# Softmax in two parts of four chunks with both slots, x normalised first, and router constants moved to a layer boundary

## The chip, the cores and the metric

The kernel runs on the 8 cores of one Trainium2 chip. Each core has TensorE (PE) for matrix products, VectorE (DVE), ScalarE (ACT), GpSimd (POOL) and SyncE (SP), which issues the DMAs. The metric is the device time in microseconds of the slowest core. All times below are of that kind; the profile is of one execution, on its slowest core, core 4.

## The reference

The input x is [128 sequences, 64 tokens, 256 features]. Four layers follow each other, each added to x:

```
x = x + L0(x)    attention, 16 heads of 64, given bias, a null key from cond, mask bk0, layer norm out
x = x + L1(x)    cosine attention: q and k l2-normalised and scaled, times 8,
                 bias from a small MLP over relative positions, mask bf1, layer norm out
x = x + L2(x)    8 experts, the top 2 chosen by a router on x and cond, plus a shared expert
x = x + L3(x)    attention as in L0, with its own weights
```

An attention layer is

```
xn   = layernorm(x, g_in)
q    = (xn @ Wq) in 16 heads ;  k, v = split(xn @ Wkv)   # one k and v for all heads
sim  = q @ [null_k, k]^T + [null_bias, bias], masked, causal
attn = softmax(sim)                                       # over 65 keys
out  = layernorm((attn @ [null_v, v]) @ Wo, g_out)
```

## The kernel before

The batch is split over the cores, 16 sequences of 64 tokens each; no data pass between cores. A core's x is 8 tiles of 128 rows (2 sequences). Work on an attention layer goes in two units of four tiles, so there are six units: (L0, g0), (L0, g1), (L1, g0), (L1, g1), then the experts, then (L3, g0), (L3, g1), and 24 tiles of attention, numbered 0 to 23 (tile = 4 * unit + t). Tiles 0 to 7 are L0, 8 to 15 are L1, 16 to 23 are L3.

Each engine has its own list of instructions, written out in a fixed order by the program; semaphores connect them, and no scheduler changes the order. What an engine does next is the next row of its list, and a waiting row holds up everything behind it.

A unit begins with its projections, called items: transposes of the normalised x (`xT`, two), `kv`, `q0` to `q7`, the transposes of keys or values (`kvt`, and in L1 `kT` between q4 and q5). In the first unit of L0 and of L3 the items of the next unit are spread over the steps of the tiles (`spread`); in all others they come at the end of the unit (`late`). Products are of three parts: a weight is split in a high and a low part by `prepare` (ScalarE the high one, L1063; VectorE the low one, L1641), and x is split in the same way (ScalarE L1113, VectorE `low_xT` L1780).

A tile's 16 heads are 8 chunks n (rows of 128 of the transposed queries, two heads each) by 2 slots s; head number slot * 8 + n. Scores lie as [128, 16, 64] in two PSUM banks. The softmax of a tile is done in two halves. Its pipeline, by engine:

- VectorE: in L1 `scaled` (L1844, times the query norms), `biased` (L1856, adds the bias), `top` (L1860, the maximum); later `total` (L1870, the sum) and `inverse` (L1873).
- GpSimd: `shift` (L1442, minus the maximum) and `normalise` (L1451, times the inverse, into pr, after a memset of the null column, L1437). It also takes the inverse square roots (`root`, L1459) for x, y, keys and the position norms, the causal selects of the biases (`bias_causal`, L1364) and some constants (`router_constants`).
- ScalarE: `exponentials` (L1170), the copy of the transposed probabilities (`take_probs`, L1175), of the values' output (`take_out`, L1149, into oT), and of the output product (`take_y`, L1157).
- TensorE, at step t: `scores(t)` (L764, behind the mask L757), `out_projection(t-2)` (L812) in four quarters, `probs_transposed(t-1)` (L776) and `values(t-1)` (L793) between them.

Behind the output product, VectorE takes the statistics of y (`y_begin`: L1733, L1736, L1756), centres it (L1757), and after GpSimd's root adds it to x and takes x's statistics for the next layer (`y_end`: L1746, L1774, L1775). `query_norms` (L1809 to L1816, 12 instructions) is the inverse norm of queries, from column sums that TensorE makes with `query_sums` (L739); `keys` (L1796 to L1802) scales the keys after their own root (`krn`).

In the start, ScalarE prepares kv's weights, then normalises x, while VectorE transposes the router's operands; TensorE makes 16 steps of warm-up (32 products), the router's transposes and the second warm-up of 4 steps. GpSimd makes the router's constants (`identb`, `lower`, `w3T`, `selE`).

## Time and profile before

| | us |
|---|---|
| median of 3 runs | 425.18 |
| lowest, highest | 424.14, 450.24 |
| profiled execution, its own time | 425.57 |
| span of core 4, the slowest | 423.8 |
| spans of the other cores | 418.3 to 422.5 |
| busy: TensorE | 382.4 (90%) |
| busy: VectorE | 283.5 (67%) |
| busy: ScalarE | 213.7 (50%) |
| busy: GpSimd | 175.9 (42%) |

The span is the time from the first to the last instruction on one core; 1.8 us of the profiled execution's time lie outside the span of the slowest core. The chain of work that ended last is 60% TensorE, 19% VectorE, 6% issue, 5% ScalarE and 5% GpSimd. A row of the timeline gives start, duration, engine and line, and in brackets the idle time ahead of it with what ended that. A row of busy time by stretch gives the stretch, its length, then busy us and number of instructions (x) of TensorE, TensorE's weight loads, VectorE, ScalarE and GpSimd, then the granted clock, the DMA share and GB/s. The granted clock is TensorE's, 1.00 for 2.4 GHz and 0.50 for 1.2 GHz.

### The profile page before, as it was taken

The numbers are of one execution on the slowest core, as the hardware profiler recorded it, in microseconds if no ns is written. First come the engines' busy times: TensorE is split into PE (matmuls) and PEld (weight loads), VectorE is DVE, ScalarE is ACT, GpSimd is POOL, SyncE is SP. The second block draws the span as 40 slices with busy tenths as digits, with TensorE's granted clock in tenths as the row PEclk, the third lists the DMA queues.
The fourth block names the chain that finished last, engine by engine and source line by source line (L and its number), as shares of the span: only waits on it lengthen the run. The fifth ranks groups of instructions, "written<-read, shape, count | busy, mean of one in ns | idle before, by whom it ended". The sixth has DMA issues, their size and how long they took to land.

```text
span 423.8 us, 9334 instructions; the slowest of 8 cores (418.3 to 423.8 us)
## 1 busy us (share of the span) xinstructions
PE 382.4 (90%) x3662; PEld 293.7 (69%) x3670; DVE 283.5 (67%) x636; ACT 213.7 (50%) x390; POOL 175.9 (42%) x256
## 2 busy tenths in 40 slices
PE   4598999999799887998898899999999989999984
PEld 4476766766577565766666688888888767767762
DVE  2636879999726899429878776766556343568763
ACT  1467475657244545865564325322525475665651
POOL 4646455656501565304773632200000213668851
PEclk9799999999898998999999999999999999999999
DMA  6650300230000008400000019000000000000020
GB/s 158 143 163 3 124 2 3 59 107 0 2 2 2 2 2 233 140 2 3 2 2 0 2 6 248 22 2 0 2 0 2 0 2 2 2 2 2 2 76 25
DMA packets 24788, 16.40 MB, mean 39 GB/s; under 512 B 10896, under 2 KB 23976, under 8 KB 24744
## 3 DMA queue, kind: packets, MB, share of 16 engines
q1 hardware_dynamic: 24744, 15.80, 14.2%
q8 instruction: 29, 0.48, 0.5%
q14 instruction: 15, 0.12, 0.1%
HBM read 14.74 MB, written 1.06 MB: 37 GB/s over the span
## 4 chain that ended last, share of the span: by engine, by line
PE 60%; DVE 19%; issue 6%; ACT 5%; POOL 5%; DMA 2%; SPq 1%; ACTq 0%; DVEq 0%; POOLq 0%
PE y_ps L812 10%; PE proj_ps L724 8%; PE pair_ps L724 8%; PE scores_ps L938 6%; PE pv_ps L968 4%; PE prT_ps L776 3%; PE y_ps L968 3%; PE pv_ps L938 3%; DVE sc L1856 3%; PE prT_ps L938 3%; PE pv_ps L793 3%; DVE den L1870 3%; POOL pr L1451 2%; ACT oT L1149 2%; DMA wo_late<-in_L_cond_wg 2%
## 5 line engine op out<-in xcount | busy, mean ns | idle before, releaser
L1442 POOL TENSOR_TENSOR sc<-sc,mx 128x520 f32<-128x520 f32 x48 | 51.2, 1067 | 103.0 <-DVE mx L1860 102.8
L812 PE MATMUL y_ps<-wo_late,oT 128*128 128x256 f32 x240 | 61.0, 390 | 3.2 <-ACT oT L1149 2.5
L1175 ACT ACTIVATE prT<-prT_ps 128x512 f32<-128x512 f32 x48 | 28.6, 596 | 67.9 <-PE prT_ps L776 67.9
L1451 POOL TENSOR_TENSOR pr<-sc,rc 128x512 f32<-128x512 f32 x48 | 51.5, 1073 | 0.0
L812 PEld LDWEIGHTS y_ps<-wo_late,oT 128*128 128x128 f32 x240 | 43.2, 194 | 9.2 <-ACT oT L1149 3.8
L776 PE MATMUL prT_ps<-ident,pr 128*128 128x128 f32 x192 | 30.9, 285 | 11.4 <-POOL pr L1451 11.4
L1870 DVE TENSOR_REDUCE den<-sc 128x8 f32<-128x520 f32 x48 | 32.8, 683 | 10.6 <-ACT sc L1170 10.6
L776 PEld LDWEIGHTS prT_ps<-ident,pr 128*128 128x128 f32 x192 | 22.3, 144 | 21.7 <-POOL pr L1451 15.6
L1860 DVE TENSOR_REDUCE mx<-sc 128x8 f32<-128x520 f32 x48 | 33.3, 694 | 5.1 <-DVE sc L1856 0.5
L1856 DVE TENSOR_TENSOR sc<-scores_ps,bias_late 128x512 f32<-128x512 f32 x32 | 22.0, 689 | 21.2 <-PE scores_ps L764 20.6
L812 PE MATMUL y_ps<-wo_early,oT 128*128 128x256 f32 x128 | 33.5, 399 | 1.1 <-ACT oT L1149 1.0
L1170 ACT ACTIVATE sc<-sc 128x520 f32<-128x520 f32 x48 | 30.4, 633 | 5.7 <-POOL sc L1442 5.5
L1459 POOL TENSOR_TENSOR rstd<-rs_in,minus_half 128x4 f32<-128x4 f32 (+2 forms) x12 | 10.1, 840 | 55.3 <-DVE rs_in L1692 45.1
L764 PEld LDWEIGHTS scores_ps<-kT,qT 64*64 64x64 f32 x1536 | 26.8, 135 | 6.7 <-issue 5.1
L812 PEld LDWEIGHTS y_ps<-wo_early,oT 128*128 128x128 f32 x128 | 23.8, 199 | 5.8 <-ACT oT L1149 1.0
L1125 ACT ACTIVATE qT<-pair_ps 128x512 f32<-128x512 f32 x28 | 16.7, 598 | 21.3 <-PE pair_ps L724 21.2
L764 PE MATMUL scores_ps<-kT,qT 64*64 64x64 f32 x1536 | 26.7, 218 | 0.0
L793 PE MATMUL pv_ps<-prT,vv 64*64 64x512 f32 x192 | 26.1, 615 | 0.1
L1297 ACT ACTIVATE hid_high<-qT 128x512 fp32r<-128x512 f32 x20 | 12.6, 630 | 26.9 <-PE y_ps L968 18.7
L1149 ACT ACTIVATE oT<-pv_ps,vectors_late 128x512 f32<-128x512 f32 x32 | 20.3, 684 | 6.6 <-PE pv_ps L793 6.4
L2007 DVE TENSOR_TENSOR hid_low<-qT,hid_high 128x512 fp32r<-128x512 f32 x20 | 15.2, 762 | 8.8 <-ACT hid_high L1297 8.6
L724 PE MATMUL pair_ps<-xT_even_high,wq_high 128*128 128x512 f32 x56 | 19.2, 424 | 1.2 <-ACT qT L1125 1.2
(363 smaller groups left out, 903.3 us busy)
## 6 DMA issues: line engine op xcount, KB each, us to landing
wq_landing<-in_L_cond_Wq SPq DMA_DIRECT2D x3, 1024.0 KB, 8.5
X<-in_x SPq DMA_DIRECT2D x4, 256.0 KB, 6.2
wo_early<-in_L_cond_Wo SPq DMA_DIRECT2D x1, 1024.0 KB, 9.2
wo_late<-in_L_cond_Wout SPq DMA_DIRECT2D x1, 1024.0 KB, 10.0
wo_early<-in_L_cond_w_down SPq DMA_DIRECT2D x1, 1024.0 KB, 7.0
wq_landing<-in_L_cond_w_gate SPq DMA_DIRECT2D x2, 512.0 KB, 9.4
qT<-in_L_cond_w_up SPq DMA_DIRECT2D x2, 512.0 KB, 8.8
wo_late<-in_L_cond_Wo SPq DMA_DIRECT2D x1, 1024.0 KB, 6.9
```

Source lines behind the costliest of these rows:

```text
L724: last = nc.tensor.matmul(out_bank, lhsT, rhs, start=(i == 0), stop=(i == len(steps) - 1))
L764: last = nc.tensor.matmul(scores_ps[b * S:(b + 1) * S, s * NP + n, :], qT[rows_of, par, n, t * P + b * S:t * P + (b + 1) * S], kT[rows_of, ...
L776: last = nc.tensor.transpose(prT_ps[:, n, :], pr[:, half * NP // 2 + n].rearrange("p s j -> p (s j)"), ident[:, :])
L793: last = nc.tensor.matmul(pv_ps[r * DH:(r + 1) * DH, b], vv[s * S:(s + 1) * S, u % 2, t, b, :], prT[s * S:(s + 1) * S, :, b * S:(b + 1) * ...
L812: last = nc.tensor.matmul(y_bank(tile), oT[:, tile % 2, n, :], w["wo"][:, n, :], start=(n == 0), stop=(n == NP - 1))
L938: last = nc.tensor.matmul(bank, lhsT, rhs, start=(n == 0), stop=(n == len(steps) - 1))
L1170: nc.scalar.activation(sc_of(tile)[:, heads, :], sc_of(tile)[:, heads, :], ACT.Exp).then_inc(exp_done, 1)
L1442: nc.gpsimd.tensor_tensor(sc_of(tile)[:, heads, :], sc_of(tile)[:, heads, :], mx[:, heads].unsqueeze(2).to_broadcast([P, HALF, S + 1]), AL ...
L1451: nc.gpsimd.tensor_tensor(pr[:, :, half, :], sc_of(tile)[:, heads, 0:S], rc[:, heads].unsqueeze(2).to_broadcast([P, HALF, S]), ALU.mult).t ...
L1856: tt(sc_of(tile)[:, heads, 0:S], scores_ps[:, heads, :], bias[:, heads, :], ALU.add).then_inc(scores_used, 1)
L1860: nc.vector.tensor_reduce(mx[:, heads], sc_of(tile)[:, heads, :], AX_X, ALU.max).then_inc(max_ready, 1)
L1870: own.add(nc.vector.tensor_reduce(den[:, heads], sc_of(tile)[:, heads, :], AX_X, ALU.add))
```

## The change

The change moves instructions on all engines and alters the shape of the softmax halves.

1. The start: ScalarE normalises x first and prepares the weights of kv and q behind the copies of xT; VectorE makes the low parts of xT first and the router's operands after the norm of the second x; TensorE makes the router's transposes behind q3 and its product behind q6, and the second warm-up has 14 steps. GpSimd's router constants go from the start to behind unit 1.
2. A half of the softmax was one slot with all 8 chunks and is now both slots with 4 chunks (`of_half`). `probs_transposed(tile, half)` waits for its own half of pr, not for both; `normalise` waits for the transposes of the same half of the tile before.
3. In L1, `exponentials(tile, 1)` on ScalarE goes ahead of `take_out(tile - 1)`.
4. On VectorE, the centring is a part of its own (`y_centre`) behind the first `sums`; `y_end` goes ahead of the second `sums` where the next layer needs x.
5. `query_norms(u, 1)` goes behind the first maximum, and TensorE's scores ahead of the last `query_sums`.
6. `prepare("L1", "q", 1)` on VectorE, for unit 2, goes from behind `y_end` to ahead of tile 7's sums.

The core of the diff:

```diff
-WARM_UP = (16, 4)
+WARM_UP = (16, 14)
...
+        def of_half(ap, half):
+
+            both = ap.rearrange("p (s n) -> p s n", s=2) if len(ap.shape) == 2 else ap.rearrange("p (s n) j -> p s n j", s=2)
+            return both[:, :, half * NP // 2:(half + 1) * NP // 2]
...
             def probs_transposed(tile, half):
-                if half == 0:
-                    pe.wait_ge(pr_ready, 2 * tile + 2)
+                pe.wait_ge(pr_ready, 2 * tile + half + 1)
...
+                scores(u, t)
                 if t == 0 and follows_late(u):
                     for n in range(NP - 2, NP):
                         query_sums(u, n)
-                scores(u, t)
...
             def exponentials(tile, half):
-                heads = slice(half * HALF, (half + 1) * HALF)
                 sa.wait_ge(shifted, 2 * tile + half + 1)
-                nc.scalar.activation(sc_of(tile)[:, heads, :], sc_of(tile)[:, heads, :], ACT.Exp).then_inc(exp_done, 1)
+                logits = of_half(sc_of(tile), half)
+                nc.scalar.activation(logits, logits, ACT.Exp).then_inc(exp_done, 1)
...
+                if cosine:
+                    exponentials(tile, 1)
                 place(4)
                 if behind >= 1:
                     for b in range(SEQ):
                         take_out(tile - 1, b)
-                if cosine:
-                    exponentials(tile, 1)
...
             def normalise(tile, half):
-                heads = slice(half * HALF, (half + 1) * HALF)
                 pool.wait_ge(rc_ready, 2 * tile + half + 1)
                 if tile:
-                    pool.wait_ge(prT_done, 2 * tile)
+                    pool.wait_ge(prT_done, 2 * (tile - 1) + half + 1)
...
             for u in range(MOE_AFTER):
                 unit(u)
+                if u == 1:
+                    router_constants()
...
+                if u == 1 and t == TPG - 1:
+                    prepare("L1", "q", 1)
...
+                elif finishes(u, t):
+                    in_turn(sums(tile, 0))
+                    y_centre(tile - 3)
+                    if needs_x(u, t):
+                        y_end(tile - 3)
+                    in_turn(sums(tile, 1))
```

GpSimd at the boundary of unit 1 and unit 2, between tile 7's `normalise` and the root of the key norms (krn). Before:

```order
L1451 TENSOR_TENSOR pr<-sc,rc 128x8x64
L1437 MEMSET sc 128x8 [waits prT_done,rc_ready]
L1451 TENSOR_TENSOR pr<-sc,rc 128x8x64
L1364 AFFINE_SELECT bias_late<-bias_late 64x1024 [waits bias_filled]
L1364 AFFINE_SELECT bias_late<-bias_late 64x1024 [waits pool_link]
L1459 TENSOR_TENSOR krn<-rs_in,minus_half 128x4 [waits square_ready,bias_ready]
```

After the change, in the same place (identb, lower, w3T and selE are the router's constants):

```order
L1458 TENSOR_TENSOR pr<-sc,rc 128x2x4x64
L1373 AFFINE_SELECT bias_late<-bias_late 64x1024 [waits bias_filled]
L1373 AFFINE_SELECT bias_late<-bias_late 64x1024 [waits pool_link]
L1373 AFFINE_SELECT identb<-identb 128x128 [waits bias_ready]
L1397 MEMSET lower 128x64 [waits pool_link]
L1373 AFFINE_SELECT lower<-lower 128x64 [waits pool_link]
L1400 MEMSET w3T_even 128x512 [waits pool_link]
L1400 MEMSET w3T_odd 128x512 [waits pool_link]
L1401 MEMSET selE 128x1024 [waits pool_link]
L1373 AFFINE_SELECT selE<-selE 128x1024 [waits pool_link] x3
L1467 TENSOR_TENSOR krn<-rs_in,minus_half 128x4 [waits square_ready,sel_ready]
```

Eight rows of constants now stand between the selects of the bias and the root of the key norms.

VectorE at the end of tile 7, from the low parts of xT to the first step on the keys of unit 2. Before:

```order
L1780 TENSOR_TENSOR xT_even_low<-pair_ps,xT_even_high 128x512 [waits xT_high]
L1870 TENSOR_REDUCE den<-sc 128x8 [waits exp_done]
L1873 RECIPROCAL rc<-den 128x8 [waits link]
L1870 TENSOR_REDUCE den<-sc 128x8 [waits exp_done,link]
L1873 RECIPROCAL rc<-den 128x8 [waits link]
L1746 SCALAR_TENSOR_TENSOR X<-y_sb,rstd,X 128x256 [waits y_centred,root_ready,link]
L1774 BN_STATS stats<-X 128x6 [waits link]
L1775 BN_AGGR mv<-stats 128x2 [waits link]
L1641 SCALAR_TENSOR_TENSOR wq_low<-wq_landing,vectors_late,wq_high 128x1024 [waits prep_high,w_proj_landed_L1]
L1659 SCALAR_TENSOR_TENSOR vectors_late<-vectors_late 128x64 [waits root_ready]
```

After:

```order
L1793 TENSOR_TENSOR xT_even_low<-pair_ps,xT_even_high 128x512 [waits xT_high]
L1650 SCALAR_TENSOR_TENSOR wq_low<-wq_landing,vectors_late,wq_high 128x1024 [waits prep_high,w_proj_landed_L1]
L1882 TENSOR_REDUCE den<-sc 128x2x4 [waits exp_done]
L1885 RECIPROCAL rc<-den 128x2x4 [waits link]
L1770 SCALAR_TENSOR_TENSOR y_sb<-y_sb,mv,vectors_early 128x256 [waits link]
L1755 SCALAR_TENSOR_TENSOR X<-y_sb,rstd,X 128x256 [waits root_ready,y_centred,link]
L1787 BN_STATS stats<-X 128x6 [waits link]
L1788 BN_AGGR mv<-stats 128x2 [waits link]
L1882 TENSOR_REDUCE den<-sc 128x2x4 [waits exp_done]
L1885 RECIPROCAL rc<-den 128x2x4 [waits link]
L1668 SCALAR_TENSOR_TENSOR vectors_late<-vectors_late 128x64 [waits root_ready,link]
```

wq_low has moved to the front of this stretch, and the second sum of the softmax to its end.

ScalarE in tiles 8 and 9, the first of L1: sc is the exponential, prT the transposed probabilities, oT the values' output. Before:

```order
L1170 ACTIVATE sc<-sc 128x520 [waits shifted]
L1157 ACTIVATE y_sb<-y_ps 128x256 [waits y_done]
L1149 ACTIVATE oT<-pv_ps,vectors_late 128x8x64 [waits pv_done,w_rest_landed_L1]
L1149 ACTIVATE oT<-pv_ps,vectors_late 128x8x64 [waits pv_done]
L1170 ACTIVATE sc<-sc 128x520 [waits shifted]
```

After:

```order
L1180 ACTIVATE sc<-sc 128x2x260 [waits shifted]
L1167 ACTIVATE y_sb<-y_ps 128x256 [waits y_done]
L1180 ACTIVATE sc<-sc 128x2x260 [waits shifted]
L1159 ACTIVATE oT<-pv_ps,vectors_late 128x8x64 [waits pv_done,w_rest_landed_L1]
L1159 ACTIVATE oT<-pv_ps,vectors_late 128x8x64 [waits pv_done]
```

The second exponential of the tile stood behind the two rows of oT and stands ahead of them now.

## Rows read from the trace of the kernel before

**Rows 1.** Busy time by stretch, core 4 (columns explained in the section on time and profile).

```profile
9.46:16.34 6.88, 2.59 (x21) 1.97 (x19) 3.45 (x9) 3.80 (x8) 6.13 (x10) 0.90 0.79 201
17.00:21.00 4.00, 4.00 (x15) 3.53 (x14) 3.99 (x7) 0.30 (x1) 1.46 (x4) 0.50 0.56 92
64.00:108.00 44.00, 40.36 (x528) 29.31 (x520) 41.49 (x94) 26.78 (x49) 27.89 (x38) 1.00 0.16 41
110.50:113.50 3.00, 3.00 (x9) 2.35 (x8) 2.08 (x6) 0.95 (x2) 0.93 (x2) 0.51 0.00 0
142.70:160.10 17.40, 14.02 (x200) 10.07 (x200) 16.33 (x36) 7.86 (x14) 10.18 (x14) 1.00 0.01 2
```

**Rows 2.** Timeline of the start: start us, us, engine, line, operation, tiles, [idle before <-releaser].

```profile
5.17 5.23 PE L621 MATMUL prT_ps<-ident 128*128 128x128 f32 x32 [5.17 <-DMA X<-in_x]
...
9.54 0.23 DVE L1703 SCALAR_TENSOR_TENSOR shift_x<-mv,rstd 128x4 f32<-128x4 f32 x1 [1.23 <-POOL rstd L1459]
...
12.54 0.69 ACT L1063 ACTIVATE wkv_high<-wkv_landing,vectors_early 128x128 fp32r<-128x128 f32 x2 [10.45 <-DMA vectors_early<-in_null_kv]
...
13.14 1.08 ACT L1095 ACTIVATE xn<-X,shift_x,rstd 128x256 f32<-128x256 f32 x2
...
13.48 0.17 PE L633 MATMUL y_ps<-ident,wo_late 16*64 16x16 f32 x1 [3.07 <-DMA wo_late<-in_L_cond_wg]
```

**Rows 3.** Chain that ended last, start of the program: start us, us, what.

```profile
19.09 2.56 PE proj_ps L724 x6
...
25.53 1.40 PE proj_ps L724 x6
...
33.93 0.34 PE scores_ps L757 x4
```

**Rows 4.** Waits of TensorE, 64 to 108 us: us in total, times, longest.

```profile
PE prT_ps L776 <- POOL pr L1451: 0.8, 2, 0.5
```

**Rows 5.** Timeline at the boundary L0 to L1, and the same selects in L0.

```profile
32.02 2.44 POOL L1364 TENSOR_SCALAR_AFFINE_SELECT bias_early<-bias_early 64x1024 f32<-64x1024 f32 x2
...
107.15 1.39 DVE L1641 SCALAR_TENSOR_TENSOR wq_low<-wq_landing,vectors_late,wq_high 128x1024 fp32r<-128x1024 f32 x1
...
107.41 3.42 POOL L1364 TENSOR_SCALAR_AFFINE_SELECT bias_late<-bias_late 64x1024 f32<-64x1024 f32 x2
...
108.46 1.16 DVE L1659 SCALAR_TENSOR_TENSOR vectors_late<-vectors_late 128x64 f32<-128x64 f32 x1
...
108.59 0.74 PE L724 MATMUL pair_ps<-xT_even_high,wq_low 128*128 128x512 f32 x2 [2.26 <-DVE wq_low L1641]
...
112.90 1.02 POOL L1459 TENSOR_TENSOR krn<-rs_in,minus_half 128x4 f32<-128x4 f32 x1 [2.07 <-DVE rs_in L1577]
...
121.26 0.60 PE L709 MATMUL pair_ps<-ident,xn 128*128 128x128 f32 x4
```

**Rows 6.** Timeline of tile 8, the first of L1.

```profile
129.89 0.41 PE L757 MATMUL scores_ps<-mask_rows_bf,seq_rows 64*64 64x512 bf16 x4
...
130.08 0.19 DVE L1809 TENSOR_SCALAR rs_in<-pv_ps 128x32 f32<-128x32 f32 x1 [3.55 <-PE pv_ps L739]
...
140.75 0.69 DVE L1870 TENSOR_REDUCE den<-sc 128x8 f32<-128x520 f32 x1 [1.37 <-ACT sc L1170]
```

**Rows 7.** Waits of TensorE, 130 to 232 us.

```profile
PE prT_ps L776 <- POOL pr L1451: 8.9, 7, 2.6
```

**Rows 8.** Waits of VectorE, 199 to 217 us (tiles 12 to 14).

```profile
DVE den L1870 <- ACT sc L1170: 1.3, 2, 0.8
```

**Rows 9.** Timeline of the tail.

```profile
407.32 1.27 ACT L1149 ACTIVATE oT<-pv_ps,vectors_late 128x512 f32<-128x512 f32 x2 [0.49 <-PE pv_ps L793]
...
408.95 0.66 PE L776 MATMUL prT_ps<-ident,pr 128*128 128x128 f32 x4 [1.67 <-POOL pr L1451]
```

**Rows 10.** Groups by line and form: busy us, mean ns | idle before.

```profile
L1844 DVE TENSOR_TENSOR scores_ps<-scores_ps,qr 128x512 f32<-128x512 f32 x16 | 11.0, 685 | 0.3 <-DVE qr L1816 0.2
...
L1856 DVE TENSOR_TENSOR sc<-scores_ps,bias_late 128x512 f32<-128x512 f32 x32 | 22.0, 689 | 21.2 <-PE scores_ps L764 20.6
```

90 lines of the change are left out of this document (46 added, 44 removed).

## The prediction

> **What bounds the kernel now.** I read the busy table first: TensorE is busy 90% of the span, VectorE 67%, and the chain of work that ended last is 60% TensorE and 19% VectorE. Averages say little here, so I went through the stretches, asking in each which wait ends last. The busy time by stretch [rows 1] shows five different situations. From 64 to 108 us (tiles 4 to 7) both TensorE and VectorE are busy over 90% of the time. From 142.7 to 160.1 (tiles 9 and 10, the cosine layer) VectorE is busy 16.33 of 17.40 us and TensorE only 14.02. In 17 to 21 and in 110.5 to 113.5 TensorE is busy throughout, but at a granted clock of 0.50 and 0.51, its 1.2 GHz level. So time can be won at the start, at the change from layer 0 to layer 1, in those L1 tiles that hold a wait, and at the tail; not where an engine is already full.
>
> **The start.** Before the change, ScalarE waits for null_kv and starts its weight preparation at 12.54, and only then normalises x (13.14 to 14.22), although VectorE had what that needs at 9.54; TensorE waits 3.07 us for the router's operands, until 13.48 [rows 2]. The chain then reads: 8 warm-up products to 19.09, kv in 2.56 us at the low clock where later groups of six take 1.40, the last q done at 33.93 [rows 3]. Now xn comes at about 9.8 to 10.9 (1.08 us), and the 8 transposes of it end 1.3 to 1.4 us later, near 12.3. 14 warm-up steps are 28 products; at 0.163 us each (5.23/32, [rows 2]) they end at 16.9. kv then starts at full clock, since TensorE has had work since 5.17 with short gaps, and takes 1.40: 18.3. The q groups follow in 12.3 us, as before (21.65 to 33.93), less 0.4 because the first two ran partly at the low clock (1.54 and 1.67 us instead of 1.40); the router's six small products add 0.4 and its waits at most 0.2: 30.8 instead of 33.9. **Gain 3.1 us.** Is something else late next? VectorE's weight preparation (kv 0.65, q 2.47) is done by 16 to 18 now that the router's operands (3.0 us of work there) come later; Pool's bias of L0 must be ready at about 31; it ended at 34.7, and 6.9 us of constants were ahead of it [rows 1], so it is ready near 29.8. Both covers are thin (1 to 2 us). Bounds: 1.5, if the DMA landings of wkv or the bias set the start after all, and 5, if the warm-up is not the limit.
>
> **Tiles 0 to 7.** Probabilities by half mean that the first transposes wait for one `normalise` instead of two. Where did TensorE wait for that? In 64 to 108 twice, 0.8 us together, 0.5 of it in the last tile [rows 4]. I take 0.3 for tile 4 (the tile 7 part goes into the boundary). Tiles 5 and 6 run with both engines full and give nothing. **Gain 0.3.**
>
> **The boundary L0 to L1, the one loss.** Before, TensorE waits 2.26 us for wq_low, whose preparation (1.39 us) starts on VectorE only at 107.15; after it the clock falls to 0.51 for 3 us [rows 1, 5]. Moving that preparation ahead of the sums removes the wait, but it pushes the second `sums` and so the last `normalise` of tile 7 back: wq_low 1.39, y_centre 0.76 and y_end 1.3 stand ahead of it now. On GpSimd the order then is pr(7,1), the two selects of bias_late, the router constants, and only then the root for the key norms. The selects began at 107.41, when pr(7,1) was done; now that is at 110.1. Selects of 2.5 (2.44 at 32.02, 3.42 here, where VectorE worked at their side [rows 5]) and constants of 6.9 (9.46 to 16.34 at the start) follow, and the root, 1.0, ends at 120.6 instead of 113.9; the four products of VectorE behind it end at 122.3, and before at 115.6. The kT transposes started at 121.26 [rows 5], so 5.7 us of slack are eaten and they start about 1.0 late. TensorE, which came to that place earlier, stands idle there for 3 to 4 us; before, 2.26 idle us were followed by 3 us at half clock. I charge that once more, 1.4 us. The 2.26 us that were won are absorbed in the idle time. **Loss 2.4 us.** Bounds: a gain of 3.5 (neither the key path nor the clock is late, and the wait of 2.26 is gone) and a loss of 4 (constants slower by a third).
>
> A row speaks against these constants beside VectorE's work: one product of 128x64 on VectorE took 1.16 us at 108.46, ending with GpSimd's select [rows 5]; such small ones take some 0.2 elsewhere in this kernel. The Trainium skill, page "SBUF — State Buffer", section "Who interferes with whom", says that the two engines share a port pair under an exclusive lock, so that a VectorE instruction with two SBUF inputs and a GpSimd one that reads SBUF wait for each other. The trace agrees in that row. By that rule the 6.9 us are a floor and the key path a microsecond or two later, which is rival 2 below.
>
> **Layer 1, unit 2.** (a) The norms of the last queries now come behind the first maximum, and the scores ahead of the last query sums. Before, scores start at 129.89, while VectorE waits 3.55 us and computes norms from 130.08 to 132.77 [rows 6]; all the while scores are complete from 131.3. Now scores start near 127.6, the first maximum runs beside the sums, and the norms come in the gap: the second maximum ends 1.1 earlier. (b) In tile 8 VectorE waits 1.37 us for exponential (8,1), which stood behind the values' output (1.27) on ScalarE [rows 6]; ahead of it, that wait goes: 1.35. (c) TensorE's waits for probabilities in L1 are 8.9 us, seven of them, up to 2.6 [rows 7]. They vanish by name, but in tiles 9 and 10 VectorE is full [rows 1], so nothing is won there; the waits move to the scores. (d) Tile 11: 0.5, since VectorE is then busy with the next unit's norm of x. **Gain 2.95.**
>
> **Unit 3.** The same order of norms gives 1.2; in tiles 13 and 14 VectorE waits 1.3 us in all for the exponential [rows 8], which goes. At the entry to the experts y_centre and y_end stand ahead of the second sums, which delays the copy that the router needs by 0.7 to 1. **Gain 1.5.** What `y_centre` and `y_end` themselves cost is as before; they only change place.
>
> **The experts, L3, the tail.** The expert stage is untouched but for a stricter wait on two chunks, long satisfied. L3's tiles are bound by TensorE. At the tail the transposes wait 1.67 us for the second half's probabilities, until 408.95; now they need only the first, but TensorE then meets the output product, which needs oT, done at 408.59 [rows 9]: 0.9 of the 1.67. **Gain 0.9.**
>
> **The new form of the softmax instructions.** Both slots of four chunks make every operand four-dimensional. One instruction has that form already: L1844 takes 685 ns where L1856, same size, plain form, takes 689 [rows 10]. I take 0. Bounds: 0 and the tenth that a longer row pattern could cost.
>
> **The sum.** 3.1 + 0.3 - 2.4 + 2.95 + 1.5 + 0.9 = 6.35 us. The profiled execution took 425.57 (span 423.8, 1.8 around it), so it would be 419.2; the median of the three runs is 0.4 lower: **418.8**, with 416.8 to 421 as its own range.
>
> **Rivals.** (1) *The boundary costs nothing* (0.25): the constants take their 6.1 busy us and not 6.9, and the clock stays up; the kT transposes are not late. For it: the slack was 5.7 us, GpSimd was busy for only 6.13 of the 6.88 us of its constants [rows 1], and tile 7 may give its second half sooner than I count, since its sums are a mere 0.9 us of work. Against it: the count above is 1 us over with the selects already at their quicker time. Time: 418.8 - 2.4 = 416.4, down to 414.6 if the start gives 5 as well. The Trainium skill, page "TensorE: Matmul & The Clock Gate", section "What's actually happening", says that an idle TensorE falls to half rate; the windows in rows 1 agree, and by it the idle time before kT is charged, as in my sum. (2) *The constants are slower in the new place* (0.17): the selects of bias_late took 3.42 there and 2.44 elsewhere, a ratio of 1.4; on 6.9 that is 2.7 more, all on the key path: 421.5. (3) *The order on ScalarE costs TensorE* (0.08): with the second exponential ahead, oT comes 0.63 later, and the output product waits for it; the 2.64 of unit 2 (b) and unit 3 turn into that wait: 421.4, and 422 with its repeats. (4) *Slower than before* (0.05): the strided form is dearer where VectorE is full. VectorE runs 8 such instructions in each of the 8 L1 tiles, 64 in all, and there it is the limit. From 0.10 us more on each (6.35/64), 15% of the 0.69, the gain is gone; at 0.25 more it is 418.8 + 16 = 434.8. For it: the inner rows are as short as before, 64 elements, but there is one more step between them. Against it: the row of L1844. The forecast keeps 0.45.
>
> **How the numbers follow.** The range holds the forecast, cases 2 and 3, and nearly all of 1: 414.6 to 423.6; case 4 and the far end of 1 are left out. A measurement of this kernel can tell about 2% from no change: below 416.7 is faster. That is case 1 and a little of the forecast's low end, 0.29; slower than 433.7 is a part of case 4, 0.03; the rest, 0.68, is within 2%.
>
> **What the profile after would show.** Start: ScalarE's first work is xn at about 9.8, kv at 16.9 with a granted clock near 1, the last q done at about 31, the first maximum at 32. Boundary: no wait for wq_low; instead a wait of TensorE for xn ahead of the kT transposes (line 709 before) of 3 to 4 us, with GpSimd's constants from 112.6 to 119.5 on the old time scale, and a low clock behind it. L1: no wait of VectorE for the exponential in tiles 8, 13 and 14; a period still of 8.6 in tiles 9 and 10, with TensorE now waiting for VectorE's other work. Tail: y_ps waits for oT. I would be wrong in the sign if the four-dimensional instructions showed 0.8 us instead of 0.69, and too low if GpSimd's constants took over 8 us.

## The result, and the profile after

The changed kernel takes 427.63 us, the median of five runs (426.65 to 428.53), beside 424.14 for the kernel before. The ratio is 1.0075 with a 95% interval of 1.0051 to 1.0098: slower by 3.5 us, where 6.4 us of gain were forecast. It is inside the 2% band, but it moved the other way, and it lies outside the range of 414.6 to 423.6. The 424.14 is the median of five executions of the kernel before in its usual state; the slow one (450.24, one die at a lower clock), which stood among the three of the table of time and profile, is left out here.

One point on reading first. The metric is the slowest of eight cores, and in this kernel the cores are not alike. Over all timed runs of the kernel before, the median core has a span of 421.1 and the slowest core of a run 422.4; over the five of the changed kernel these are 422.8 and 425.9. So 1.7 us of the loss are on the median core and 1.8 us are a wider spread. In the profiled execution of the changed kernel the slowest core is 6, with 424.9, and it loses its 2.8 us over the median at the start and in tiles 0 to 7. The tables therefore take, for each step of the program, the median of the eight cores of the profiled run, with the smallest and the largest in brackets. A step is measured between the starts of the scores (the mask product, L757 before, L766 after) of two tiles.

```
stretch (us)                        before                after          forecast
start to scores of tile 0           31.4 [30.4, 33.9]     28.6 [28.2, 29.8]   -3.1
tile 0 to tile 7                    60.9 [60.9, 61.1]     60.9 [60.9, 63.4]   -0.3
tile 7 to tile 10                   51.7 [49.7, 52.1]     55.6 [54.8, 58.2]   -0.05
tile 10 to tile 14                  58.9 [58.9, 60.1]     60.3 [59.5, 61.1]   -1.7
tile 14 to tile 16                 137.8 [137.8, 137.8]  136.0 [136.0, 136.1]  -0.3
tile 16 to tile 23                  56.6 [56.5, 56.6]     56.9 [56.9, 56.9]    0
tile 23 to the end                  23.7 [23.7, 23.8]     23.1 [23.0, 23.1]   -0.9
```

Here the forecast's terms are put to the stretch in which they fall: the loss of 2.4 at the boundary, 1.1 of the query norms and 1.35 of tile 8 make the third row; 0.5 of tile 11 and 1.2 of unit 3's norms the fourth, and the waits of tiles 13 and 14 less the entry to the experts the fifth. The seven rows add up to +0.4 measured and -6.35 forecast. Of that error of 6.75 us, 3.95 lie in the third row and 3.1 in the fourth; the fifth gives 1.5 back, and the start, the tiles 0 to 7, L3 and the tail add 0.24 to 0.3 each. The metric is off by 9.9 us, not 6.75: the rest lies in the spread of the cores and in the difference between the profiled execution and the timed ones.

The start came near the forecast in its size, but not by its parts. On core 4, from which the forecast was read, the scores of tile 0 begin at 28.7 instead of 33.9 (forecast 30.8), with 1.4 us of the gain from an earlier landing of x. On the median core the projection of kv starts 3.3 us earlier (forecast 1.8), since the 28 products of the warm-up take 0.12 us each and not 0.163, and from there to the scores it takes 0.4 us longer (forecast 1.2 shorter):

```profile
10.04 3.29 PE L630 MATMUL prT_ps<-ident 128*128 128x128 f32 x28
...
13.09 0.71 PE L733 MATMUL proj_ps<-xT_even_high,wkv_high 128*128 128x512 f32 x2
```

The rows from here on are of core 4 (span 421.8) where no other is named, the core of the rows before. Its busy time by stretch at the boundary, after:

```profile
98.00:103.50 5.50, 5.03 (x22) 3.73 (x22) 5.30 (x10) 3.24 (x6) 1.66 (x3) 1.00 0.01 3
103.50:106.00 2.50, 0.23 (x2) 0.09 (x1) 2.40 (x7) 1.12 (x2) 2.12 (x3) 1.00 0.00 0
106.00:109.00 3.00, 3.00 (x20) 2.07 (x20) 1.26 (x3) 0.58 (x2) 2.50 (x6) 0.58 0.00 0
109.00:112.00 3.00, 3.00 (x14) 2.09 (x12) 0.00 (x0) 0.54 (x2) 2.62 (x4) 0.50 0.00 0
112.00:115.00 3.00, 3.00 (x22) 2.49 (x22) 0.00 (x0) 1.11 (x2) 2.77 (x3) 0.50 0.00 0
115.00:118.00 3.00, 3.00 (x22) 1.85 (x21) 1.61 (x4) 1.12 (x2) 0.39 (x1) 0.72 0.00 0
```

TensorE stands nearly still from 103.5 to 106, and then works for 10 us at half clock, where before it was about 3 us [rows 1]. The timeline of the same core says what it waited for, and what stood in the way:

```profile
103.97 1.10 DVE L1669 SCALAR_TENSOR_TENSOR vectors_late<-vectors_late,krn 128x64 f32<-128x64 f32 x1
...
105.10 0.42 DVE L1802 COPY ksb<-proj_ps 128x256 f32<-128x256 f32 x1
105.44 0.41 DVE L1803 COPY v_sb<-proj_ps 128x256 f32<-128x256 f32 x1
...
105.91 0.77 PE L733 MATMUL proj_ps<-xT_even_high,wq_high 128*128 128x512 f32 x2 [2.27 <-DVE v_sb L1803]
...
118.66 0.60 PE L718 MATMUL pair_ps<-ident,xn 128*128 128x128 f32 x4
```

The wait of 2.26 us for wq_low [rows 5] has become one of 2.27 for the copies that free the projection bank (take_kv). These copies stand behind y_end, the second sums and the null key on VectorE, before and after the change; before, wq_low hid them. All eight cores wait 2.27 or 2.28 us for the copies. The null key's product (L1669) took 1.10 us beside GpSimd's last `normalise`, while its neighbour of the same size took 0.19, so up to 0.9 us of the copies' delay may come from there. The transposes of the keys (L718) were not waited for on this core: TensorE came late itself. On core 1, where the clock stayed up, it had both waits:

```profile
108.02 0.74 PE L733 MATMUL proj_ps<-xT_even_high,wq_high 128*128 128x512 f32 x2 [2.28 <-DVE v_sb L1803]
...
119.25 0.66 PE L718 MATMUL pair_ps<-ident,xn 128*128 128x128 f32 x4 [2.73 <-DVE xn L1815]
```

GpSimd's constants come next, on core 4 again:

```profile
104.94 2.43 POOL L1373 TENSOR_SCALAR_AFFINE_SELECT bias_late<-bias_late 64x1024 f32<-64x1024 f32 x2
107.52 0.29 POOL L1373 TENSOR_SCALAR_AFFINE_SELECT identb<-identb 128x128 bf16<-128x128 bf16 x1
...
110.71 3.57 POOL L1373 TENSOR_SCALAR_AFFINE_SELECT selE<-selE 128x1024 bf16<-128x1024 bf16 x3
114.36 1.03 POOL L1467 TENSOR_TENSOR krn<-rs_in,minus_half 128x4 f32<-128x4 f32 x1
```

They take 6.8 us from 107.52 to 114.3, as at the start [rows 1]; the forecast's length for them was right. VectorE, though, had nothing to do beside them: it waited 8.0 us for the root (krn).

In L1, the timeline of TensorE on core 4 for tiles 9 and 13 (start, duration, idle time ahead and what ended it):

```profile
134.14 0.41 PE L766 MATMUL scores_ps<-mask_rows_bf,seq_rows 64*64 64x512 bf16 x4 [0.62 <-DVE sc L1870]
...
137.90 3.78 PE L820 MATMUL y_ps<-wo_early,oT 128*128 128x256 f32 x8 [2.42 <-ACT oT L1159]
...
194.94 0.41 PE L766 MATMUL scores_ps<-mask_rows_bf,seq_rows 64*64 64x512 bf16 x4 [0.62 <-DVE sc L1870]
198.70 3.63 PE L820 MATMUL y_ps<-wo_late,oT 128*128 128x256 f32 x8 [2.41 <-ACT oT L1159]
...
207.40 1.99 PE L820 MATMUL y_ps<-wo_late,oT 128*128 128x256 f32 x8 [0.21 <-ACT oT L1159]
```

Eight products of the output take 1.99 us at full clock and 3.63 and 3.78 behind the two long waits. The waits of TensorE from 130 to 232 us changed their name, from the probabilities (8.9 us, [rows 7]) to oT:

```profile
PE y_ps L820 <- ACT oT L1159: 7.7, 5, 2.4
PE scores_ps L766 <- DVE sc L1870: 1.2, 2, 0.6
```

And VectorE's waits for the exponential, which the order was to remove (3.2 us from 128 to 220 before), are still there:

```profile
DVE den L1882 <- ACT sc L1180: 3.3, 2, 1.9
```

The four-dimensional forms cost nothing; the answer to [rows 10]:

```profile
L1870 DVE TENSOR_TENSOR sc<-scores_ps,bias_late 128x512 f32<-128x512 f32 x32 | 22.0, 689 | 22.1 <-PE scores_ps L773 20.1 <-POOL pr L1458 1.4
L1859 DVE TENSOR_TENSOR scores_ps<-scores_ps,qr 128x512 f32<-128x512 f32 x16 | 11.0, 686 | 6.2 <-PE scores_ps L773 6.1
```

### The profile page after: what moved, and what is told of

It is laid out like the page before. It is cut to its first block, busy times and chain, and to the rows that moved or that the text cites. A ratio compares the mean times of both kernels' runs of the same rounds, so it can differ in the third digit from the quotient of the medians.

```text
span 424.9 us, 9378 instructions; the slowest of 8 cores (421.7 to 424.9 us)
## 1 busy us (share of the span) xinstructions
PE 387.9 (91%) x3682; PEld 296.9 (70%) x3690; DVE 283.2 (67%) x636; ACT 213.4 (50%) x390; POOL 173.4 (41%) x256
## 4 chain that ended last, share of the span: by engine, by line
PE 52%; DVE 14%; issue 4%; ACT 3%; POOL 1%; ACTq 0%; DVEq 0%; POOLq 0%
PE y_ps L820 9%; PE proj_ps L733 6%; PE scores_ps L946 6%; PE pair_ps L733 6%; PE pv_ps L976 4%; PE y_ps L976 3%; PE pv_ps L946 3%; PE prT_ps L946 3%; PE prT_ps L784 2%; DVE sc L1870 2%; DVE scores_ps L1859 2%; PE pv_ps L801 2%; ACT oT L1159 2%; DVE den L1882 1%; PE y_ps L748 1%
## 5 line engine op out<-in xcount | busy, mean ns | idle before, releaser
L820 PE MATMUL y_ps<-wo_late,oT 128*128 128x256 f32 x240 | 63.0, 400 | 9.4 <-ACT oT L1159 7.0
L1185 ACT ACTIVATE prT<-prT_ps 128x512 f32<-128x512 f32 x48 | 28.6, 596 | 59.0 <-PE prT_ps L784 59.0
L1458 POOL TENSOR_TENSOR pr<-sc,rc 128x512 f32<-128x512 f32 x48 | 52.8, 1099 | 0.0
L820 PE MATMUL y_ps<-wo_early,oT 128*128 128x256 f32 x128 | 31.9, 385 | 3.6 <-ACT oT L1159 3.2
L820 PEld LDWEIGHTS y_ps<-wo_early,oT 128*128 128x128 f32 x128 | 22.7, 190 | 7.7 <-ACT oT L1159 3.2
L1135 ACT ACTIVATE qT<-proj_ps 128x512 f32<-128x512 f32 x20 | 11.9, 597 | 18.7 <-PE proj_ps L733 18.7
```

The lines of the kernel that those rows point to most:

```text
L820: last = nc.tensor.matmul(y_bank(tile), oT[:, tile % 2, n, :], w["wo"][:, n, :], start=(n == 0), stop=(n == NP - 1))
L1458: nc.gpsimd.tensor_tensor(pr[:, half * NP // 2:(half + 1) * NP // 2].rearrange("p n s j -> p s n j"), of_half(sc_of(tile), half)[:, :, :, ...
```

## The experiments

Ratios are to the kernel before, on the same chip. The stretches are medians of the eight cores, with the smallest and the largest where the cores differ.

**One thing undone or cured in the changed kernel.** The first four runs. e1 puts ScalarE's order in L1 back:

```diff
-                if cosine:
-                    exponentials(tile, 1)
                 place(4)
                 if behind >= 1:
                     for b in range(SEQ):
                         take_out(tile - 1, b)
+                if cosine:
+                    exponentials(tile, 1)
```

> The changed kernel with one thing undone: in L1 ScalarE copies the values' output (oT) ahead of the second exponential again, as before the change. Theory A (the order on ScalarE is the main loss): TensorE's wait for oT in 130 to 232 us, 7.7 us in five pieces up to 2.4, falls under 2 us; the low clock behind the first of them (0.5 for 138 to 142 in the changed kernel) goes on most cores; from the scores of tile 12 to those of tile 16 it is 153.5 us again instead of 155.6; in all 3 to 5 us faster than the changed kernel, 423 to 424. Theory B (the new halves themselves cost, ScalarE's order is innocent): within 1 us of the changed kernel, and tiles 12 to 16 stay at 155.6. Theory C (the waits only change their name): VectorE waits for the exponential by 1.4 us in tile 8 as before the change, and the time from tile 8 to tile 12 is that of before, 59.1 to 60.6.

Measured: 424.17, ratio 0.9991 (0.996 to 1.0022), 3.5 us under the changed kernel. Tile 10 to 14 takes 57.9 instead of 60.3, and TensorE's wait for oT is 0.9 us in all; the granted clock from 182 to 232 is 1.00 on all cores, 0.97 in the changed kernel. That is theory A. B falls. Of C one half holds: tiles 8 to 12 take 59.7, in its range, but VectorE does not wait for the exponential there.

e2 moves the two copies on VectorE at tile 7's end:

```diff
                 if u == NG:
                     null_key_end()
-                take_kv(u)
+                else:
+                    take_kv(u)
...
                     y_centre(tile - 3)
+                    if tile == NG * TPG - 1:
+                        take_kv(u + 1)
                     if needs_x(u, t):
```

> The changed kernel with one step of VectorE moved: at the end of tile 7 the two copies that take keys and values (take_kv) out of the projections stand behind y_centre and no longer behind y_end, the second sums and the null key. Theory A (the change turned TensorE's wait of 2.3 us for wq_low into one of 2.3 us for these copies, and the low clock of 10 us behind it is what the boundary costs): that wait goes, the granted clock stays near 1 in the 12 us behind it, and the time from the scores of tile 7 to those of tile 8 falls from 37.6 (median of the cores) to 33 or 34; in all 3 to 4 us faster than the changed kernel. Theory B (the forecast: the key norms' root behind the router's constants decides): then TensorE waits as long ahead of the transposes of the keys, the time from tile 7 to tile 8 falls by less than 1 us, and the clock falls there instead.

Measured: 431.84, ratio 1.0139 (0.9964 to 1.0314), too wide to rank against the changed kernel, and no gain: theory B. The wait for the copies is gone, and the next one stands there, for the keys behind the router's constants. The waits of TensorE on core 4, 88 to 130 us:

```profile
PE pair_ps L718 <- DVE xn L1815: 5.9, 1, 5.9
```

This is the wait that the forecast had named (3 to 4 us), hidden in the changed kernel by the one ahead of it. The clock falls behind it instead; tile 7 to 8 takes 36.8 [36.4, 38.6] instead of 37.5.

e3 has both edits.

> The changed kernel with both edits of the two runs ahead: oT ahead of the second exponential in L1, and the copies of keys and values early at the end of tile 7. If each cures its own loss, the gains add up: 6 to 8 us faster than the changed kernel, 420 to 421, and faster than the kernel before by about 1%. If both cure the same thing (one low clock in each run, wherever it falls), the sum is no more than the larger of the two.

Measured: 427.73, ratio 1.0078 (1.0043 to 1.0113). No sum of gains: the wait of 5.9 us is there, and tile 7 to 8 takes 36.4 to 40.4. L1's tiles 10 to 14 take 58.3.

e4 puts the router's constants back at the start (the call of router_constants behind the first root instead of behind unit 1).

> The changed kernel with the router's constants back at GpSimd's start, everything else as changed. By the forecast's term for the boundary, they stand in the key path there and cost 1 us and more at tile 8; the start would lose what their move gave. Theory A (they cost nothing at the boundary, since in the changed kernel keys are ready near 117 and TensorE comes to them at 118.7): the time from tile 7 to tile 8 stays within 0.3 us of 37.6. For the start: the bias of L0 is ready 6.9 us later, at about 31.5, while scores of tile 0 are ready at 30: the first step of tile 0 is 1.5 to 2 us later. In all 1 to 3 us slower than the changed kernel. Theory B (the forecast's): the boundary is 1 to 3 us shorter.

Measured: 425.94, ratio 1.0045 (1.0009 to 1.0081). That is 1.7 us under the changed kernel, with overlapping intervals, where 1 to 3 us more were expected; the median core is at 419.4 (422.8 in the changed kernel). The loss expected at the start was too high: 29.2 instead of 28.6, 0.6 us for 6.9 us of GpSimd's work. At the boundary both theories fall: the median of tile 7 to 8 is 31.5, 6 us under the changed kernel, and the cores part. All have the same wait for the copies, 2.28 us, and beside it none over 0.6. Busy time by stretch on core 0:

```profile
104.00:107.00 3.00, 0.80 (x3) 0.67 (x4) 2.90 (x7) 1.07 (x2) 2.68 (x4) 1.00 0.00 0
107.00:110.00 3.00, 3.00 (x28) 2.01 (x26) 1.62 (x5) 1.12 (x2) 1.68 (x2) 1.00 0.00 0
110.00:113.00 3.00, 3.00 (x40) 2.40 (x40) 0.57 (x2) 1.89 (x4) 0.00 (x0) 1.00 0.00 0
```

and on core 5 of the same execution:

```profile
104.00:107.00 3.00, 0.72 (x4) 0.24 (x3) 2.90 (x8) 1.12 (x2) 2.08 (x3) 1.00 0.00 0
107.00:110.00 3.00, 3.00 (x23) 2.23 (x24) 1.66 (x4) 1.12 (x2) 2.28 (x3) 0.70 0.00 0
110.00:113.00 3.00, 3.00 (x14) 1.96 (x15) 1.25 (x4) 0.33 (x1) 0.00 (x0) 0.50 0.00 0
113.00:116.00 3.00, 3.00 (x18) 2.32 (x16) 0.00 (x0) 0.79 (x2) 0.00 (x0) 0.50 0.00 0
116.00:119.00 3.00, 3.00 (x20) 1.77 (x19) 0.00 (x0) 1.12 (x2) 0.00 (x0) 0.50 0.00 0
119.00:122.00 3.00, 3.00 (x8) 1.66 (x7) 0.00 (x0) 0.01 (x1) 0.00 (x0) 0.52 0.03 5
```

Five cores go from tile 7 to tile 8 in 31.5 us, one in 32.9 (its clock is low for about 3 us), two in 37.6 (low for some 14 us). One and the same wait costs 0, 1.4 or 6 us more, by how long the clock is low behind it. In the profiled run of the changed kernel the clock fell right behind the copies' wait on six cores, for 10 to 14 us; core 3 fell later, behind the wait for the keys, for 7 us, and took 37.5; core 1 did not fall, waited 2.7 us for the keys as well, and took 33.9. The constants beside the wait do not decide it: in the changed kernel, e1, e9 and e15, where they run beside it, the clock falls right behind it on 14 of 32 cores, and here, where they don't, on three of eight. That the slowest core of the changed kernel is further from the median has more than one cause: in the profiled execution it is the start, in the other four the slowest core is among those of the lowest mean clock (0.967 to 0.972, others up to 0.994).

The Trainium skill, page "TensorE: Matmul & The Clock Gate", section "What's actually happening", says that the rate follows how busy the engine has been recently and that the point of its change varies from run to run. The second agrees as far as it goes: here two cores of one execution differ, even in whether the clock falls. The first is not borne out on core 5, which is busy 3.00 of 3.00 us at 0.50 from 110 to 119; the measurement decides.

e5 has all three edits.

> The changed kernel with three edits: oT ahead of the second exponential in L1, the copies of keys and values early at the end of tile 7, and the router's constants back at GpSimd's start. Theory A (the boundary has two waits one behind the other, first the copies, 2.3 us, then the keys behind the router's constants, 5.9 us in the run with the copies early; either one can bring the low clock): with both causes gone TensorE waits under 1 us in all there, the granted clock stays at 1 on all cores, and the time from the scores of tile 7 to those of tile 8 is 29 to 30 us on all cores (31.5 with the 2.3 us wait at full clock). In all 412 to 415, 2.5% faster than before. Theory B (the low clock comes in any case, by the power or the load of the chip): the time from tile 7 to tile 8 stays spread over 31 to 38.

Measured: 416.09, ratio 0.9809 (0.9781 to 0.9837). Theory A: tile 7 to 8 takes 29.0 on all eight cores, and no core's mean clock is under 0.993. With the wait for the copies at full clock (e4) the same stretch took 31.5: the wait itself costs 2.5 us, and with the low clock 8.6. The time lies 1 us above the expectation. In the profiled execution (417.25) one core lost 4.1 us between tile 0 and tile 2 (below); the others have no trace.

**One part of the change alone, in the kernel before.** e6 is the kernel before with ScalarE's new order in L1.

> The kernel before with one part of the change: in L1 the second exponential ahead of oT on ScalarE. Theory A (this order by itself loses): TensorE waits for oT 1 to 2.5 us in most L1 tiles, the time from the scores of tile 12 to those of tile 16 grows from 153.5 by 2 us or more, 2 to 5 us slower than before. Theory B (the forecast: VectorE's waits for the exponential, 1.4 us in tile 8 and 1.3 in tiles 13 and 14, go and TensorE has slack): 2 to 3 us faster. Theory C (only together with the halves does it lose, because the values wait for the second half only then): within 1 us of before.

Measured: 422.14, ratio 0.9951 (0.9933 to 0.997): it gains 2 us. TensorE has the same wait for oT, 2.38 us in tile 13, at full clock:

```profile
192.00:196.00 4.00, 1.88 (x76) 1.18 (x68) 3.79 (x9) 2.49 (x5) 2.42 (x5) 1.00 0.03 6
196.00:200.00 4.00, 3.74 (x21) 3.22 (x22) 3.69 (x8) 2.15 (x4) 3.46 (x5) 1.00 0.00 0
```

The same place in the changed kernel, with the wait of 0.62 us for the score banks 3.8 us ahead of it:

```profile
194.90:198.70 3.80, 1.34 (x69) 1.14 (x69) 3.57 (x10) 1.85 (x4) 2.93 (x6) 0.99 0.01 4
198.70:202.00 3.30, 3.30 (x8) 2.67 (x9) 3.03 (x5) 1.28 (x2) 2.67 (x3) 0.50 0.00 0
```

So the order on ScalarE is a gain alone and a loss in the whole change. The time and VectorE's waits for the exponential, which are gone, are B's; that TensorE has slack is not borne out, as the wait for oT shows.

e7 is the kernel before with the new start, the constants staying at GpSimd's start.

> The kernel before with the new start alone (x normalised first, weights behind it, 14 warm-up steps, the router's operands late), the router's constants staying at GpSimd's start. If the start is worth what the forecast says, the scores of tile 0 begin 2.5 to 3 us earlier (median of the cores 28.5 to 29 instead of 31.4), and the rest of the program is as before, tile 7 to tile 8 in 34 to 35: 421 to 422. If the bias of L0, behind the constants, is late, the first scores wait and tile 2 gains 1 us or less.

Measured: 421.69, ratio 0.9937 (0.9912 to 0.9962). The time is as expected. The scores of tile 0 begin at 29.6, 1.8 earlier, where 2.5 to 3 were expected; the rest is as before.

e8 is the kernel before with the new halves.

> The kernel before with the new halves alone (both slots of four chunks, each transposed as soon as it is ready), every order as before. If the strided forms cost nothing, the instructions of the softmax take 0.69 us on VectorE and 1.07 on GpSimd as before; the tail, from the scores of tile 23 to the end, falls from 23.75 to 23.1; tiles 12 to 16 take 153.5 or up to 0.6 less. In all 0.5 to 1.5 us faster. If they cost, 64 instructions by 0.1 us show it in L1: 3 us slower or more from tile 8 to tile 16.

Measured: 424.93, ratio 1.0013 (0.9999 to 1.0026), no difference, where 0.5 to 1.5 us of gain were expected. The tail is 0.64 shorter, L3's tiles 16 to 23 are 0.3 longer, and L1's tiles 10 to 14 take 59.3 instead of 58.9. The forms are as fast as before.

**What meets ScalarE's order in the change.** e9 takes back the place of the query norms (VectorE) and of the scores (TensorE), in tiles 8 and 12 alone:

```diff
+                if t == 0 and follows_late(u):
+                    for n in range(NP - 2, NP):
+                        query_sums(u, n)
                 scores(u, t)
-                if t == 0 and follows_late(u):
-                    for n in range(NP - 2, NP):
-                        query_sums(u, n)
...
+                if t == 0 and UNITS[u][0] == "L1":
+                    query_norms(u, 1)
...
-                if t == 0 and UNITS[u][0] == "L1":
-                    query_norms(u, 1)
```

> The changed kernel with one thing undone: in tiles 8 and 12 the query norms stand ahead of the first maximum on VectorE again, and TensorE's last query sums ahead of the scores; the second exponential stays ahead of oT. Theory A (the early scores put TensorE 2 us ahead of VectorE, so that its wait of 0.6 us for the score banks and the one of 2.4 us for oT fall into the same 4 us, and the clock falls there; each alone does not do it): the wait of 2.4 for oT stays, but without the 0.6 ahead of it, the clock stays at 1.00 in 180 to 232, tiles 12 to 16 take 152.3 (155.6 in the changed kernel), tiles 8 to 12 take 59.1; 3 to 4 us faster than the changed kernel, as in the run with oT first. Theory B (oT behind the exponential brings the low clock whatever stands ahead of it, once the halves are new): tiles 12 to 16 stay above 154.5.

Measured: 424.06, ratio 0.9996 (0.9987 to 1.0006), 3.6 us under the changed kernel. Tiles 8 to 12 take 59.1 and tiles 12 to 16 take 151.8 on all cores, 155.6 in the changed kernel. The times are those of theory A, but not all of its steps. On five cores the clock still falls once, in tile 12 (0.59 from 190 to 194 on core 4), where TensorE is ahead of VectorE; it costs nothing, and on those cores the wait for oT in tile 13 is 0.75 us or less. On the other three it is 2.11, with the clock at 1.00.

That the two waits close together bring the fall is consistent with the traces and not shown in full. In tile 13 the pair has the clock fall on all 16 cores of the changed kernel and e4, and a single wait of 2.1 to 2.5 us there on none of 14 cores (e6, e9, e10). But the same pair in tile 9 has it fall on four of eight cores in the changed kernel and three of eight in e4, and in the kernel before a single wait, the 2.26 us for wq_low, does so on six of eight. Why the clock falls in one place and not in another stays open.

**The versions that the runs point to.** e10 has the copies early, the constants behind the root of the key norms, norms back; e11 is e10 with y_centre ahead of the sums and y_end behind them; e12 is e5 with the constants behind the root.

> The version that the runs point to: the changed kernel with the copies of keys and values early at the end of tile 7, the router's constants on GpSimd behind the root of unit 2's key norms (it was idle there for 13.9 us), and the norms of queries as before the change; the second exponential stays ahead of oT. If each part gives what it gave alone: 29 us from tile 7 to tile 8, 59.1 from 8 to 12, 152.3 from 12 to 16, and 0.5 less at the start than with the constants there: 413.5 to 415, 2.5% faster than before. If the constants' new place delays the first softmax of L1, tile 8 to tile 12 is over 60.

> The version that the runs point to, but with the centring of y ahead of the sums and y_end behind both, as before the change (in the tiles that do not end a unit's third step). The forecast gave the move of y_end nothing but a loss at the entry to the experts (0.7 to 1). If that is right, this is 0.5 to 1 us faster than with the change's order, all of it between tile 12 and tile 16; if the move of y_end is what spares VectorE a wait in L1, tiles 8 to 12 take 0.5 us more.

> The changed kernel with the copies of keys and values early, the router's constants behind the root of the key norms, and oT first in L1, with the early scores of the change kept. It differs from the run with the constants at the start by their place alone: if they delay the first scores of L0 there, the scores of tile 0 begin 0.5 us earlier here and the rest is the same, 415.5; tile 7 to tile 8 in 29 us. If TensorE's wait for the keys comes back, since the constants run beside VectorE's key products, it is 1 us longer at tile 8.

Measured: 416.49 (ratio 0.9819, 0.9798 to 0.9839), 416.04 (0.9809, 0.9773 to 0.9845) and 416.24 (0.9809, 0.977 to 0.9848): one result within their intervals, about 2% faster than before and all above what was expected. e10 takes 30.8 from tile 7 to tile 8, where 29 was expected, as the scores of tile 8 stand behind the query sums again. Tile 7 to 16 takes 242.7, 241.8 and 241.8 (before 248.6, changed 252.7). In e12 the scores of tile 0 begin at 28.8, 0.4 earlier than in e5, tile 7 to 8 takes 29.0, and the wait for the keys is not back. The move of y_end costs 1.1 us between tiles 8 and 12 (59.7 in e10, 58.6 in e11) and nothing from 12 to 16; both cases of e11's expectation had it otherwise. In e12 the constants run beside VectorE's work on the keys and the norms, and take 6.8 us again (109.5 to 116.3). It is VectorE that pays: a product L1827 took 0.96 us, where it takes 0.19 otherwise:

```profile
112.70 3.58 POOL L1373 TENSOR_SCALAR_AFFINE_SELECT selE<-selE 128x1024 bf16<-128x1024 bf16 x3
...
115.36 0.96 DVE L1827 TENSOR_TENSOR rs_a<-rs_b 128x32 f32<-128x32 f32 x1
...
116.81 0.19 DVE L1827 TENSOR_TENSOR rs_a<-rs_b 128x32 f32<-128x32 f32 x1
```

The median core is at 411.4 to 412.4 and the slowest at 414.4 to 414.8 in the three.

**The spread at the start.** In six of the eleven profiled executions with the new start one or two cores lose 1.5 to 5 us between tile 0 and tile 2 (with the old start once, core 0 of e16). VectorE on core 4 of e11:

```profile
31.39 0.15 DVE L1611 CAST wo_late<-wo_late 128x1 f32<-128x1 int32 x1 [4.06 <-DMA wo_late<-in_L_cond_null_attn_bias]
```

The first scores queue behind the operands of the position MLP. In the changed kernel cores 1 and 6 wait 2.3 and 1.5 us there; on the other cores the DMAs have landed. e13 to e15 put that step behind the first maxima (e13 is e12 with y_end back, e14 is e11, e15 is the changed kernel, each with this move).

> The best of the orders so far put together: the changed kernel with oT first in L1 (early scores kept), copies of keys and values early, the router's constants behind the root of the key norms, the centring of y and y_end as before the change, and the first norm of the position MLP on VectorE behind the maxima of tile 0 (its root on GpSimd behind the two shifts). Theory A (the wait for the MLP's operands is what spreads the cores by 2 to 5 us): from tile 0 to tile 2 all cores take 21.3 to 22 us, the slowest core lies within 1.5 us of the median core, and the time is 412 to 413.5. Theory B (the MLP becomes the limit of tiles 0 to 4 then): tile 2 to tile 7 take 1 to 3 us more on all cores, and nothing is gained.

> As the version with the norms of queries as before the change, the second exponential first in L1, and y_end as before, now with the first norm of the position MLP behind the maxima of tile 0. Same two theories; between tiles 7 and 16 it should take 241.8 us as without that move (31.0, 58.6, 152.2), and beside the version with oT first it shows whether one of the two orders of L1 is better: within 0.5 us of each other by the sums.

> The changed kernel with the first norm of the position MLP behind the maxima of tile 0, and nothing else. If the wait for its operands cost the slowest core up to 2 us, the time is 1 to 2 us under that of the changed kernel (425.5 to 426.5), still not faster than before, since the boundary and L1 are untouched. If not, it stays at 427.6.

Measured: 418.29 (ratio 0.9849, 0.9829 to 0.9868), 417.86 (0.9849, 0.9832 to 0.9866) and 429.36 (1.0126, 1.0108 to 1.0145). Nothing is gained, as theory B has it, but not where it has it: tile 0 to 7 takes 63.2 to 64.2 instead of 60.9 on the median core, and the loss lies between tile 0 and tile 2; from tile 2 to 7 it is 39.6 as without the move. The cores come closer (slowest and median 1.3 us apart in e13, 3.1 in e12) at the slower level. TensorE now waits there for the copies of keys and values of unit 1, which stand behind the moved steps on VectorE. Its wait on core 0 of e13, 28 to 54 us (0.2 in e12):

```profile
PE proj_ps L733 <- DVE v_sb L1802: 2.6, 1, 2.6
```

So e13 to e15 do not show what the MLP itself costs: the copies ahead of its steps were not tried, nor earlier operands. e15 was expected 1 to 2 us under the changed kernel and is 1.7 above it.

**The boundary's first wait.** e16 is the kernel before with wq_low's preparation ahead of tile 7's sums.

> The kernel before with the preparation of q's second low weights for L1 moved ahead of tile 7's sums, and nothing else. Theory A (the wait changes its name: the copies of keys and values are the next on VectorE that TensorE needs, and they stand behind y_end and the null key as before): TensorE no longer waits for wq_low, but 2 us and more for the copies two groups later; the time from tile 7 to tile 8 stays 34 to 35 or grows where the clock falls. Theory B (the wait of 2.3 us is gained): 32 to 33 us from tile 7 to tile 8.

Measured by the profiled run alone (424.02, one core 5 us behind at the start): tile 7 to 8 takes 32.9 on all cores, 2.0 less than before. Theory A has the wait right, which now stands at the copies (1.5 us; 2.3 in the changed kernel), and B the time. The clock did not fall on any core. Beside the cores of the kernel before whose clock stayed up (33.9) the gain is 1.0 us; the rest is the clock that did not fall. In this one execution the move is a gain by itself.

## Why the prediction was wrong

- **The start: right in size, by terms that offset each other.** 2.8 us on the median core for 3.1: the warm-up was counted too long (kv 3.3 us earlier instead of 1.8), and the way from kv to the scores too short (0.4 us longer instead of 1.2 shorter). The value for the metric was less, because two cores of eight then waited for the MLP's operands, a DMA that the forecast did not follow.
- **Tiles 0 to 7:** 0.3 forecast, 0.0 measured.
- **The boundary failed in its mechanism.** The step that failed is "moving that preparation ahead of the sums removes the wait": the next row on VectorE that TensorE needs, take_kv, was not asked for, and a wait of 2.27 us stands there in place of the 2.26. Before the change it started at 110.9, 3.8 us behind the start of wq_low (107.15), with the null key's two products between them. Then the forecast charged the wait for the keys and a low clock of 3 us (1.4 us). The path to the keys was forecast well: on core 4, with the old time scale, the selects begin at 110.2, the root ends at 120.7 and the four products behind it at 122.4 (forecast 110.1, 120.6, 122.3). The keys' wait exists (2.7 us on cores 1 and 3, 5.9 in e2), but where the copies' wait has brought the low clock, that clock lasts 10 to 14 us and TensorE arrives later than the keys. Tile 7 to 8 reads 37.5 against 34.9, 2.6 us longer, near the 2.4 by accident: the scores of tile 8 stand ahead of the query sums now, so that 1.8 us of the work are not in it (e10 and e12 differ by that order, 30.8 and 29.0). Like for like the loss is 4.4 us.
- **Unit 2 (b) and unit 3 failed: what came is rival 3, with its price mis-sized.** I gave it 0.08 and a price of 0.63 us a tile, the length of one exponential. Of the waits of VectorE that were to go, 3.2 us, 3.3 are there after the change. TensorE's wait for oT is 2.4 us, since oT is behind a whole chain (second maximum, shift, exponential) and not behind one instruction; and it comes with half clock, 1.6 to 1.8 us on the next eight products alone. The forecast counted a changed order's price at full clock. The gain that it named is real where the clock stays: e6 is 2 us faster.
- **Unit 2 (a) and unit 3's norms failed in sign.** 1.1 and 1.2 us were to be gained by the late norms and early scores; in this change, taking them back is 3.6 us faster (e9), as taking back ScalarE's order is 3.5 us faster (e1). Either edit cures the loss in L1, so it belongs to the two together.
- **The parts do not add up.** The start and the order on ScalarE gain alone (e7, e6), the halves do nothing (e8), the preparation gains (e16), and the whole loses. The forecast had added them up. Two parts never ran alone in the kernel before: the constants' move, and the late norms with the early scores.
- **The tail:** 0.9 forecast, 0.66 measured, and 0.3 given back in L3's tiles. **The forms:** 0, right. **The constants' length:** 6.9 us, right. The changed kernel does not test rival 2, as VectorE stood still beside them; e12 does, and they were not slower there either (6.8 us).
- **"Unit 3, the entry to the experts":** a loss of 0.7 to 1 was forecast. From tile 14 to 16 e10, with the change's y_end, takes 136.0 and e11 136.4, so 0.4 us the other way; over tiles 12 to 16 they are alike. The changed kernel is 1.8 us shorter from tile 14 to 16 than the kernel before.

## What to carry to other kernels

Where a wait of the bound engine is removed, look in the waiting engine's own order for the next thing that it needs and read where that stands in the same queue: here it took over the whole idle time. Price an idle piece of TensorE by the clock behind it, not by its length: here a wait of 2.3 us cost 2.5 us on five cores and 8.6 on two of the same execution, and the metric is the slowest core. Reorderings that each look like a gain can lose together, so run the parts and the whole.

## What the runs showed of the hardware

- The same wait of 2.28 us in one execution: clock 1.00 behind it on core 0, 0.50 for some 14 us on core 5. In e4 five cores stay up, one falls for about 3 us and two for 14. With GpSimd's constants beside the wait the clock fell right behind it on 14 of 32 cores of four kernels, without them on three of eight (e4).
- The clock stays at 0.50 from 109 to 115 in the changed kernel although TensorE is busy 3.00 of 3.00 us in both windows.
- A small VectorE instruction can last as long as GpSimd's at its side: L1824, 128x32, took 1.04 us from 129.34, beside a shift of GpSimd that ran to 130.34, while its neighbours of the same shape took 0.18:

```profile
129.28 1.06 POOL L1451 TENSOR_TENSOR sc<-sc,mx 128x520 f32<-128x520 f32 x1 [13.89 <-DVE mx L1874]
129.34 1.04 DVE L1824 TENSOR_SCALAR rs_a<-rs_in 128x32 int32<-128x32 int32 x1
...
130.41 0.18 DVE L1825 TENSOR_SCALAR rs_b<-rs_a 128x32 int32<-128x32 int32 x1
```

The Trainium skill, page "SBUF — State Buffer", section "Who interferes with whom", says that whichever of the two engines issues first holds the ports that they share for its whole instruction, and the other is blocked. These rows agree: L1824 ends with GpSimd's.
